# First mixture of experts: 16-bit operands with measured scales in the up products, a shared chunk in the down products, and another order of the first tiles

## The diff under test

- The split operands of the up products (x and gate/up weights) are f16 instead of fp32r. For that, x is multiplied by 2^10, and each tile of weights by a power of two found from its sum of squares: ScalarE squares the raw tile with a running sum for each partition, GpSimd casts the sums, a ones matmul on PE (`total`) adds them over the partitions, and three small VectorE operations (`scale`) make the factor and the factor back. The latter goes into the silu and into the product with the up half.
- The sums land in a PSUM column of a bank that belongs to another part of the pair, so an up product waits until the next tile's sum has been read.
- In the half chunk, whose hidden values fill 64 of 128 partitions, the low part goes into the other 64 partitions of the high part, above a second copy of the down weights, so that 2 matmuls do the work of 3.
- The first two pairs run in another order: the square of the first tile, the scales and the gate softmax now stand ahead of the first split; the first two hidden tiles are split later.

```diff
-    DN_LOADS, WEIGHT_LOADS = (16, 16, 32), (16, 16, 48)
+    DN_LOADS, WEIGHT_LOADS = (16, 16, 48), (16, 16, 48)
+    TILES, SCALINGS, M0_X_SCALE = PARTS * PAIRS, 3, 10
...
-        x_hi = sb("x_hi", [P, NC, L], F32R)
-        x_lo = sb("x_lo", [P, NC, L], F32R)
+        x_hi = sb("x_hi", [P, NC, L], F16)
+        x_lo = sb("x_lo", [P, NC, L], F16)
         gu_raw = [sb(f"gu_raw{p}", [P, NC, WIDTH[p]], F32) for p in range(PARTS)]
-        gu_hi = [sb(f"gu_hi{p}", [P, NC, WIDTH[p]], F32R) for p in range(PARTS)]
-        gu_lo = [sb(f"gu_lo{p}", [P, NC, WIDTH[p]], F32R) for p in range(PARTS)]
+        gu_hi = [sb(f"gu_hi{p}", [P, NC, WIDTH[p]], F16) for p in range(PARTS)]
+        gu_lo = [sb(f"gu_lo{p}", [P, NC, WIDTH[p]], F16) for p in range(PARTS)]
+        squares = sb("squares", [P, NC, WIDTH[0]], BF16)
+        sums = sb("sums", [P, PARTS], F32)
+        sums16 = sb("sums16", [P, PARTS], BF16)
+        ones16 = sb("ones16", [P, P], BF16)
+        power = sb("power", [P, 1], I32)
+        scale_up = sb("scale_up", [P, PARTS], F32)
+        scale_back = sb("scale_back", [P, 2 * PARTS], F32)
...
+        def back_of(n, p):
+            at = p + PARTS if isinstance(n, int) and n < PARTS else p
+            return slice(at, at + 1)
+
+        def sum_at(n, p):
+
+            if isinstance(n, int) and n < PARTS:
+                return g.bank[2 * p][:, 0:1]
+            if isinstance(n, int) and n < PARTS + 2:
+                return y_bank[0][:, 0:1]
+            return g.bank[2 * ((p + 2) % PARTS)][:, 0:1]
...
+        def gate_rows(p, f):
+
+            return slice(REST, P) if (p, f) == (2, 1) else slice(0, P)
...
-                sp.dma_start(dn_raw[0:REST, p, 1, :], A[tag + "down_rest"][k]).then_inc(dn_loaded[p], 16)
+                for rows in (slice(0, REST), slice(REST, P)):
+                    sp.dma_start(dn_raw[rows, p, 1, :], A[tag + "down_rest"][k]).then_inc(dn_loaded[p], 16)
...
-                pool.memset(dn_raw[REST:P, 2, 1, :], 0.0).then_inc(rest_cleared, 1)
+                pool.memset(ones16[:, :], 1.0).then_inc(ones_ready, 1)
+                pool.wait_ge(ones_ready, 1)
+                pool.memset(dn_lo[REST:P, 2, 1, :].bitcast(F32), 0.0).then_inc(rest_cleared, 1)
                 pool.memset(h_rest[REST:P, 1, :], 0.0).then_inc(rest_cleared, 1)
+                pool.wait_ge(rest_cleared, 2)
+                for n in range(TILES):
+                    pool.wait_ge(gu_squared, n + 1)
+                    pool.tensor_copy(sums16[:, n % PARTS:n % PARTS + 1],
+                                     sums[:, n % PARTS:n % PARTS + 1]).then_inc(gu_cast, 1)
...
-                for p in range(PARTS):
+                for p in range(2):
                     sp.wait_ge(gu_split, 2 * p + 2)
                     load_up(sp, 1, p)
...
+                sp.wait_ge(gu_split, 6)
+                load_up(sp, 1, 2)
...
-                def round_up(k, p):
+                def square(k, n, p):
                     act.wait_ge(gu_loaded[p], 16 * k + 16)
+                    if not isinstance(n, int) or n:
+                        act.wait_ge(gu_squared, n)
+                    act.activation(squares[:, :, 0:WIDTH[p]], gu_raw[p][:, :, :], ACT.Square,
+                                   accum_out=sums[:, p:p + 1]).then_inc(gu_squared, 1)
+
+                def round_up(n, p):
+                    act.wait_ge(gu_scaled, SCALINGS * n + SCALINGS)
                     for cs in HALVES:
-                        act.activation(gu_hi[p][:, cs, :], gu_raw[p][:, cs, :], ACT.Copy).then_inc(gu_rounded, 1)
+                        act.activation(gu_hi[p][:, cs, :], gu_raw[p][:, cs, :], ACT.Copy,
+                                       scale=scale_up[:, p:p + 1]).then_inc(gu_rounded, 1)
...
-                        act.activation(h[p][rows, f, :], gates, ACT.Silu).then_inc(silu_ready, 1)
+                        act.activation(h[p][rows, f, :], gates, ACT.Silu,
+                                       scale=scale_back[gate_rows(p, f), back_of(n, p)]).then_inc(silu_ready, 1)
+                        if f == 0 and between is not None:
+                            between()
...
-                act.activation(x_hi[:, :, :], g.xnT[:, :, :], ACT.Copy).then_inc(x_rounded, 1)
-                round_up(0, 0)
+                square(0, 0, 0)
+                act.activation(x_hi[:, :, :], g.xnT[:, :, :], ACT.Copy,
+                               scale=2.0 ** M0_X_SCALE).then_inc(x_rounded, 1)
                 act.wait_ge(shift_ready, 1)
                 for t in range(NT):
                     act.activation(scores[:, t, 0:E], logits[t], ACT.Exp,
                                    bias=stat[:, t, 0:1], accum_out=stat[:, t, 1:2]).then_inc(exps_ready, 1)
-                round_up(0, 1)
-                round_up(0, 2)
-                activate(0, 0, 0)
+                round_up(0, 0)
+                square(0, 1, 1)
+                square(0, 2, 2)
+                round_up(1, 1)
+                round_up(2, 2)
                 act.wait_ge(route_turned, 1)
                 act.activation(routeT[:, :], route_bank[0:TOTAL, 0:L], ACT.Copy).then_inc(route_taken, 1)
+                square(1, 3, 0)
+                round_up(3, 0)
+                activate(0, 0, 0)
                 act.wait_ge(rest_cleared, 2)
-                round_up(1, 0)
                 round_down(0, 0)
+                square(1, 4, 1)
+                activate(0, 1, 0)
                 round_hidden(0, 0, 0)
                 round_down(0, 1)
+                round_hidden(0, 1, 0)
+                round_up(4, 1)
+                square(1, 5, 2)
                 round_down(0, 2)
                 def body(k, at, first=0):
                     for p in range(first, PARTS):
-                        activate(k, p, at)
+                        n = PARTS * k + p
+                        def square_ahead():
+                            if PARTS * at + p + 4 < TILES:
+                                square(k + 1 + (p + 1) // PARTS, n + 4, (p + 1) % PARTS)
+
+                        activate(k, p, at, square_ahead)
                         round_hidden(k, p, at)
                         if at + 1 < PAIRS:
-                            round_up(k + 1, p)
+                            round_up(n + 3, p)
                         if down_ahead(at, p):
-                            act.wait_ge(y_done, PARTS * k + p - 1)
+                            act.wait_ge(y_done, n - 1)
                             round_down(k + p // 2, (p + 1) % PARTS)
-                body(0, 0, 1)
-                with act.Fori(0, PAIRS - 2) as i:
+                body(0, 0, 2)
+                with act.Fori(0, PAIRS - 3) as i:
                     body(i + 1, 1)
+                body(PAIRS - 2, PAIRS - 2)
                 body(PAIRS - 1, PAIRS - 1)
...
-                def route_tokens(n):
...
                     for t in range(NT):
+                        if t:
+                            between()
...
+                def scale(n, p):
+                    dve.wait_ge(gu_summed, n + 1)
+                    dve.tensor_scalar(power[:, :], sum_at(n, p).bitcast(I32), -0.5 / 2 ** 23, 205.0,
+                                      ALU.mult, ALU.add).then_inc(gu_scaled, 1)
+                    dve.wait_ge(gu_scaled, SCALINGS * n + 1)
+                    dve.tensor_scalar(scale_up[:, p:p + 1].bitcast(I32), power[:, :], 2.0 ** 23, None,
+                                      ALU.mult).then_inc(gu_scaled, 1)
+                    dve.tensor_scalar(scale_back[:, back_of(n, p)].bitcast(I32), power[:, :], -2.0 ** 23,
+                                      (254 - M0_X_SCALE) * 2.0 ** 23, ALU.mult, ALU.add).then_inc(gu_scaled, 1)
+
                 def split_up(n, p):
                     for i, cs in enumerate(HALVES):
                         dve.wait_ge(gu_rounded, 2 * n + i + 1)
-                        dve.tensor_tensor(gu_lo[p][:, cs, :], gu_raw[p][:, cs, :], gu_hi[p][:, cs, :].bitcast(F32),
-                                          ALU.subtract).then_inc(gu_split, 1)
+                        dve.scalar_tensor_tensor(out=gu_lo[p][:, cs, :], in0=gu_raw[p][:, cs, :],
+                                                 scalar=scale_up[:, p:p + 1], in1=gu_hi[p][:, cs, :],
+                                                 op0=ALU.mult, op1=ALU.subtract).then_inc(gu_split, 1)
...
+                    if p < 2:
+                        dve.tensor_tensor(dn_lo[:, p, :, :], dn_raw[:, p, :, :], dn_hi[:, p, :, :].bitcast(F32),
+                                          ALU.subtract).then_inc(dn_split, 1)
+                        return
+                    dve.tensor_tensor(dn_lo[:, 2, 0, :], dn_raw[:, 2, 0, :], dn_hi[:, 2, 0, :].bitcast(F32),
+                                      ALU.subtract)
+                    dve.tensor_tensor(dn_lo[0:REST, 2, 1, :], dn_raw[0:REST, 2, 1, :],
+                                      dn_hi[0:REST, 2, 1, :].bitcast(F32), ALU.subtract).then_inc(dn_split, 1)
...
```

(111 more changed lines are left out.)

## The computation

```python
scores = softmax(x @ gate_w.T); topk_w, topk_idx = top_k(scores, 2)      # 16 experts of 352
g = silu(x @ w_gate[e]); u = x @ w_up[e]; y += topk_w[e] * ((g * u) @ w_down[e])
sh = (silu(x @ ws_gate) * (x @ ws_up)) @ ws_down                          # like two more experts
x = x + y + sh
```

## The kernel as it stood

| What | Value |
|---|---|
| Time, median of 3 (lowest to highest) | 1451.65 us (1451.21 to 1457.15) |
| Profiled execution: its time, its span | 1456.66 us, 1454.8 us |
| Busy over the span: PE, PEld, DVE, ACT, POOL | 94%, 68%, 70%, 58%, 6% |
| First mixture, first up product starts (timeline) | 520.38 us |
| First mixture, last down matmul starts (timeline) | 738.77 us |
| Window 600 to 720 us: PE, DVE, ACT busy, of 120 us | 120.00, 81.37, 60.10 us |
| The same window: granted PE clock, DMA share | 1.00, 0.52 |
| Window 516.6 to 533 us: granted PE clock | 0.76 |

### Profiler output for the unedited kernel

How to read it: one execution, slowest core, us unless ns; L and a number is a source line. 1 busy time by engine, 2 the same in 40 slices (tenths; PEclk the granted TensorE clock), 3 DMA queues, 4 the chain that set the end, 5 groups by cost and what they waited for, 6 DMA issues and landing times. The chain is left out here.

```text
span 1454.8 us, 30636 instructions
## 1 busy us (share of the span) xinstructions
PE 1362.3 (94%) x11006; PEld 991.0 (68%) x11006; DVE 1013.3 (70%) x1714; ACT 837.6 (58%) x1182; POOL 88.9 (6%) x91
## 2 busy tenths in 40 slices
PE   6899999999969989999989999978999689899999
PEld 4566555555536489999977787755666465678887
DVE  7566677666657468767547877876999842777775
ACT  3677777778754546555432223227888414587773
POOL 0000000000012300000011111110000010000000
PEclk9999999999989989999999999997999868899999
DMA  4333444333324078666116233218787141477662
GB/s 156 84 87 87 116 119 85 87 90 87 68 85 154 1 246 271 221 205 200 60 33 199 102 128 117 87 58 171 169 172 172 31 125 46 148 244 236 229 210 80
DMA packets 135903, 191.44 MB, mean 132 GB/s; under 512 B 77066, under 2 KB 98668, under 8 KB 132637
## 3 DMA queue, kind: packets, MB, share of 16 engines
q1 hardware_dynamic: 135837, 190.53, 45.1%
HBM read 154.34 MB, written 17.48 MB: 118 GB/s over the span
## 5 line engine op out<-in xcount | busy, mean ns | idle before, releaser
L174 PE MATMUL psum<-m_x_hi,m_gu_hi 128*128 128x256 f32 (+1 forms) x780 | 219.0, 281 | 0.3 <-DVE m_gu_lo L2209 0.3
L175 PE MATMUL psum<-m_x_hi,m_gu_lo 128*128 128x256 f32 (+1 forms) x780 | 218.5, 280 | 0.0
L176 PE MATMUL psum<-m_x_lo,m_gu_hi 128*128 128x256 f32 (+1 forms) x780 | 218.5, 280 | 0.0
L1670 DVE TENSOR_REDUCE x_peaks<-psum 128x2048 f32 (+1 forms) x64 | 146.3, 2290 | 50.1 <-PE psum L1548 50.1
L1812 DVE TENSOR_TENSOR e_wqp<-e_wqp,x_probs 128x1024 f32<-128x1024 f32 x124 | 142.0, 1218 | 3.6 <-ACT x_probs L1827 2.5
L1827 ACT ACTIVATE x_probs<-psum 128x1024 f32<-128x1024 f32 x128 | 124.1, 1022 | 28.7 <-PE psum L1869 26.7
L486 ACT ACTIVATE x_probs<-psum 128x1024 f32<-128x1024 f32 x128 | 124.4, 1031 | 8.9 <-PE psum L373 8.0
L486 ACT ACTIVATE x_w_raw<-psum 128x1024 f32<-128x1024 f32 x128 | 124.4, 1033 | 6.2 <-DVE x_w_lo L521 4.5
L174 PEld LDWEIGHTS psum<-m_x_hi,m_gu_hi 128*128 128x128 f32 (+1 forms) x780 | 114.8, 147 | 10.7 <-issue 5.3
L175 PEld LDWEIGHTS psum<-m_x_hi,m_gu_lo 128*128 128x128 f32 (+1 forms) x780 | 114.8, 147 | 5.7 <-issue 0.3
L176 PEld LDWEIGHTS psum<-m_x_lo,m_gu_hi 128*128 128x128 f32 (+1 forms) x780 | 114.7, 147 | 4.7
(11 more groups left out here) (350 smaller groups left out, 2855.4 us busy)
## 6 DMA issues: line engine op xcount, KB each, us to landing
m_gu_raw<-in_m_gu SPq DMA_DIRECT2D x41, 768.0 KB, 6.8
e_w<-x_keys_dram SPq DMA_DIRECT2D x45, 512.0 KB, 6.8
m_gu_raw<-in_m_gu SPq DMA_DIRECT2D x18, 1024.0 KB, 5.0
x_ctx_raw<-in_ctxT SPq DMA_DIRECT2D x64, 256.0 KB, 2.8
m_dn_raw<-in_m_down SPq DMA_DIRECT2D x16, 768.0 KB, 4.3
m_dn_raw<-in_m_down SPq DMA_DIRECT2D x18, 512.0 KB, 5.1
x_keys_dram<-x_keys_hi SPq DMA_DIRECT2D x16, 512.0 KB, 3.2
x_keys_dram<-e_wqp SPq DMA_DIRECT2D x16, 512.0 KB, 2.6
```

The source lines that it names most:

```text
L174: pe.matmul(out, a[0], b[0], start=start, stop=False, skip_group_check=True)
L175: pe.matmul(out, a[1], b[0], start=False, stop=False, skip_group_check=True)
L176: return pe.matmul(out, a[0], b[1], start=False, stop=stop, skip_group_check=True)
L1670: dve.tensor_reduce(peaks[:, t, 4 * m:4 * m + 4, bass.ds(k, 1)].rearrange("p h k -> p (h k)"), g.psum[:, at:at + BANKS, :], AX, ALU.max).t ...
```

## On the chip

The edit cost 0.89% of the run time.

The changed kernel takes 1464.53 us (median of 6, 1461.61 to 1466.57), the kernel before 1451.06 us (median of 6). The ratio is 1.0089, with a 95% interval of 1.0072 to 1.0105: slower by 0.9%, clear of the measurement, where 1444 us was forecast.

What follows compares the result with a forecast made beforehand. The prediction took TensorE alone to set the first mixture's pace, busy all 120 us from 600 to 720 us. A gain of 14 us less 6.5 made about 7.5 us faster, 1444 us, 1438 to 1452 in 8 of 10 cases.

Steps and rivals of the forecast that it cites:

- The steady part: First mixture on TensorE: faster up matmuls save 13 us, dropped down matmuls 4, sums and switches cost 3; about 14 us shorter.
- The start: Before the first up product: square of tile 0, sum, small operations, then rounding and split; it begins some 4 us later.
- A longer lower clock at the start: While TensorE idles before the first up product, it may stay longer at its lower clock, another 1 to 2 us.
- One or two waits in the reordered tiles may cost 1 us: In the reordered tiles of the mixture, one or two added waits, 1 us lost in the sum.
- The named way to a slower kernel: Mixture: squares add 6 us a pair to ScalarE; 25 us round trip with VectorE holds TensorE; 1461 us; chance of slower 0.07.

## Afterwards

### Why the prediction was wrong

The forecast was 1444 us, faster; the kernel took 1464.5 us, slower. The main cause: between the two silus of tile 2 ScalarE waited 11.3 us for the raw up weights of tile 6, whose load SyncE had issued 10.7 us later than before, behind a load of down weights that waited for a split which now ended 10.3 us later. With the load of tile 6 issued ahead of the second pair's down loads, and that of tile 7 ahead of the last of them, the changed kernel took 1452.4 us, 12.1 less, at a ratio of 0.9993 (0.9970 to 1.0015) to the kernel before; the load of tile 6 issued sooner in the kernel before changed nothing (1.0014). So the late load is 12 of the 20.5 us between forecast and measurement; ScalarE's arrears, below, are most of what is left.

- **The steady part, 14 us less: right.** Up matmuls at 0.11 us instead of 0.12, the half chunk's fewer matmuls and the cost of the sums together brought a pair from 24.06 to 22.62 us, 13.0 us over 9 pairs. The Trainium skill, "TensorE: Matmul & The Clock Gate", section "Wait — 56ns, not 53.3ns?", gives N / 2.4 GHz + 2.5 ns between warm starts, 109 ns for 256 columns: the trace's 0.109 us for f16 agrees, its 0.120 us for fp32r in the kernel before lies above.
- **The start, 4 us later, as the first square and scale now stand ahead of the first up product: right.** From the first transpose to the first up product it took 12.9 us instead of 8.2.
- **A longer lower clock at the start, 1 to 2 us: in another place.** The first stretch at 1.2 GHz cost no more than before (3.4 us of up products lay in it instead of 4.0). The 5 us of half clock came after the later waits, in two stretches of 10.2 and 6.8 us that weren't there before.
- **"One or two waits in the reordered tiles may cost 1 us": this step failed.** TensorE waited 13.5 us there, and with about 5 us of half clock behind it that is 18 us. The forecast's sum looked at the order on TensorE, ScalarE and VectorE, and not at SyncE, whose program the diff barely touches: the last down load of the second pair waits for the split of tile 2's down weights, which the later start and the new order on VectorE, about half each, moved from 543.0 to 553.3 us, and the load of tile 6 comes after it. At the same time the square made ScalarE need that load some 4 us sooner (551.9 instead of 556.3 us), between the two silus of a tile, so that the hidden product (silu times up half) waited with it.
- **The named way to a slower kernel, 1461 us: near in time, wrong in mechanism.** The squares were to lengthen the round trip of ScalarE and VectorE to 25 us a pair, which would hold TensorE throughout; it takes 22.62, next to the 22.57 of TensorE itself, which doesn't wait any more after 581 us. The forecast didn't work out how close the two would come; that TensorE's pace held is in part luck. What is true of it is the arrears: at 22.62 us a pair ScalarE never makes up what it lost in the first pairs, where with the squares cut to a quarter its round took 20.5 us until TensorE limited it. With the loads ahead TensorE still waited 4.5 us for hidden products, with small squares as well 2.7 us, and the mixture was 3.3 us shorter.

So without the late load the mixture (from the first transpose of its layer norm to that of the next stage) is 2.6 us shorter than before (225.9 against 228.4): 13 us gained, less 4.7 at the start and about 6 for ScalarE's arrears (4.5 us of waits and, by estimate, 1.7 of a 3.4 us stretch at half clock). What stays open: by the medians the change cost 13.5 us where its mixture grew by 10.0, and with the loads ahead it is level with the kernel before although its mixture is 2.6 us shorter. The rest of the span is the same code and spread over 12 us between profiles, longer where the granted clock was lower (behind the mixture 707 us at a mean of 0.95, 712 to 714 at 0.94). Whether the change has a part in that lower clock, or these 3 to 4 us are chance, wasn't settled.

### What to carry to other kernels

When a change reorders work on one engine, follow the semaphores into the queue that issues the DMAs: a load that could go out sits behind any earlier one that still waits, and a split that ends 10 us later can hold back every later load by as much. When a new pass reads an input ahead of the old first reader, ask when that input lands, and keep such a read from standing between two steps that the busiest engine waits for. A gain that is spread over all rounds (1.4 us a pair) can be lost to one wait in the first rounds, before the pipeline has run full.

### What the runs showed of the hardware

- TensorE's waits were followed by work at half speed: during a wait of 7.9 us the granted clock fell to 0.50 (1.2 GHz) for 10.2 us, in which its down matmuls started 0.43 us apart instead of 0.23, and during one of 3.1 us, soon behind it, to 0.51 for 6.8 us. With the loads ahead a wait of 3.1 us was followed by 3.4 us at 0.50; with quarter squares and a wait of 2.8 us there no such stretch came.
- Weight loads of f16 took 99 ns and those of fp32r 194 ns in the up products, yet the pace of the up matmuls went only from 0.120 to 0.109 us: it doesn't follow the length of the loads, and one of 194 ns at a pace of 0.120 us has to overlap with other work.
